# Byte probabilities for two heads in four, transposed in pairs and set apart by GpSimd

### What is the reference?

```python
x = x + xattn(layernorm(x), ctx)   # below
x = x + ffn(layernorm(x))          # fp8 weights and activations

q, k = fq_sym(q * scale, axis=-1), fq_sym(k, axis=-1)   # integers -127..127 times a scale
v = fq_sym(v, axis=keys)
attn = softmax(einsum('bhqd,bhkd->bhqk', q, k))   # 16 heads, 2048 queries x 2048 keys
attn = fq_unsigned(attn, axis=-1)                 # integers 0..255 times a scale, per row
out = einsum('bhqk,bhkd->bhqd', attn, v)
out = transpose(out).reshape(B, N, C) @ Wp + bp
```

### Which lines change?

For heads 0 and 1 of each group of four (`paired`), ScalarE writes bytes instead of 16-bit words. Two keys, 128 apart, lie in one 16-bit word. The DMA transposes 1024 words instead of 2048 into a buffer `wordsT` of two places, and a GpSimd copy per head takes the two bytes of each word apart into `probT`, as 16-bit words, for TensorE to read as before. That is 128 copies of 2048 elements on each partition. TensorE waits for the copy in these heads, and the next transpose into a place of `wordsT` waits for the copy that empties it. GpSimd's other work is put in a new order around the copies, and the loads of the weights start sooner.

```diff
+PAIRED = (0, 1)
+        wordsT = sb("wordsT", [P, 2, NT // 2, P], U16)
+        bytes_out = prob[:, :, :].rearrange("p b k -> p (b k)").bitcast(U8).rearrange(
+            "p (b h c r e) -> p b h c e r", b=PBUF, h=2, r=P, e=2)
+        halves_out = probT[:, :, :, :, :].rearrange("p g j k q -> p (g j k q)").bitcast(U16).rearrange(
+            "p (g j c e q) -> p g j c e q", g=GROUPS_KEPT, j=GROUP, e=2, q=P)
+        word_bytes = wordsT[:, :, :, :].rearrange("p b c q -> p (b c q)").bitcast(U8).rearrange(
+            "p (b c q e) -> p b c e q", b=2, q=P, e=2)
+        def paired(T):
+            return T % GROUP in PAIRED
+        def pair_number(T):
+            return T // GROUP * len(PAIRED) + T % GROUP
@@ sync
-                    wait(sp, s_pv, G - GROUPS_KEPT + 1)
-                    sp.dma_start_transpose(probT[:, G % GROUPS_KEPT, j, :, :], probh[:, j, :]).then_inc(s_probT[j], 16)
+                    if paired(T):
+                        i = pair_number(T)
+                        wait(sp, s_split, i - 1)
+                        sp.dma_start_transpose(wordsT[:, i % 2, :, :], prob[:, j, 0:KEYS // 2]).then_inc(s_probT[j], 16)
+                    else:
+                        wait(sp, s_pv, G - GROUPS_KEPT + 1)
+                        sp.dma_start_transpose(probT[:, G % GROUPS_KEPT, j, :, :], probh[:, j, :]).then_inc(s_probT[j], 16)
@@ gpsimd
+                def split(G):
+                    for j in PAIRED:
+                        i = pair_number(GROUP * G + j)
+                        pool.wait_ge(s_probT[j], 16 * (G + 1))
+                        if j == 0:
+                            wait(pool, s_pv, G - GROUPS_KEPT + 1)
+                        nc.gpsimd.tensor_copy(halves_out[:, G % GROUPS_KEPT, j, :, :, :], word_bytes[:, i % 2, :, :, :]).then_inc(s_split, 1)
                 pool.wait_ge(s_bp, 16)
+                load_weights(0)
                 for t in range(NT):
-                    load_weights(2 * t)
+                    if t > 0:
+                        spread(t - 1)
                     if t + 1 < NT:
                         pool.wait_ge(s_qT, 2 * t + 2)
                         q_repeat(t + 1)
-                    if t > 0:
-                        spread(t - 1)
+                    split(NG * t)
                     round_weights(2 * t)
                     load_weights(2 * t + 1)
+                    split(NG * t + 1)
+                    round_weights(2 * t + 1)
+                    if t + 1 < NT:
+                        load_weights(2 * t + 2)
+                    split(NG * t + 2)
                     if t > 0:
                         store(t - 1)
-                    round_weights(2 * t + 1)
+                    split(NG * t + 3)
@@ tensor
-                            pe.wait_ge(s_probT[j], 16 * (G + 1))
+                            if paired(GROUP * G + j):
+                                pe.wait_ge(s_split, pair_number(GROUP * G + j) + 1)
+                            else:
+                                pe.wait_ge(s_probT[j], 16 * (G + 1))
@@ scalar
-                    nc.scalar.activation(prob[:, T % PBUF, u * BANK:(u + n) * BANK], banks(T, u, n), ACT.Exp,
+                    if paired(T):
+                        out = bytes_out[:, T % PBUF, 0, 2 * u:2 * (u + n), :, :]
+                        src = banks(T, u, n).rearrange("p (c e r) -> p c e r", e=2, r=P)
+                    else:
+                        out, src = prob[:, T % PBUF, u * BANK:(u + n) * BANK], banks(T, u, n)
+                    nc.scalar.activation(out, src, ACT.Exp,
```

More of the change, by code:

```diff
@@ L51 @@
 HB = H // 2
+KEYS = T
+PAIRED = (0, 1)
 ROUND = 12582912.0
@@ L508, in attention @@
         s_probT = [sem(f"prob_transposed{i}") for i in range(PBUF)]
+        s_split = sem("pairs_split")
+        bytes_out = prob[:, :, :].rearrange("p b k -> p (b k)").bitcast(U8).rearrange(
[4 more added lines that the diff above has]
+            "p (b c q e) -> p b c e q", b=2, q=P, e=2)
         s_qrep, s_qT, s_q3T = sem("q_repeated"), sem("q_transposed_in_psum"), sem("q_transposed")
```

### Where does the old version spend its time?

The page is one execution under the profiler, slowest core; times in us unless marked ns, Lnnn a source line. Parts: engine busy times, 40 slices in busy tenths (PEclk is TensorE's granted clock), DMA queues, the critical chain, the costliest instruction groups (busy, mean ns, idle before and its releaser), DMA issues. The chain is left out here.

```text
span 1312.6 us, 19771 instructions
## 1 busy us (share of the span) xinstructions
PE 1058.0 (81%) x6851; PEld 427.2 (33%) x6868; DVE 1071.2 (82%) x1932; ACT 859.7 (65%) x1449; POOL 599.0 (46%) x429
## 2 busy tenths in 40 slices
PE   8999977787777877788778876877777864699997
PEld 3444422233232332233233332323323222344443
DVE  4889988888888899888988888898888882667776
ACT  1121007877877777777777776777777772688886
POOL 1221616538475474846649475473766544000000
PEclk9999985565666657565565656556665675799999
DMA  8666218999999999999999999999999994800001
GB/s 256 129 153 147 77 48 164 182 183 182 191 181 170 176 192 175 174 184 185 185 178 179 190 183 170 171 179 179 180 182 185 168 198 78 320 1 33 33 0 64
DMA packets 596498, 203.67 MB, mean 155 GB/s; under 512 B 569264, under 2 KB 576432, under 8 KB 596400
## 3 DMA queue, kind: packets, MB, share of 16 engines
q1 hardware_dynamic: 587456, 177.51, 72.4%
q0 software_dynamic: 7936, 23.08, 6.6%
q10 hardware_dynamic: 1008, 1.84, 0.4%
HBM read 45.09 MB, written 14.68 MB: 46 GB/s over the span
## 5 line engine op out<-in xcount | busy, mean ns | idle before, releaser
L834 ACT ACTIVATE prob<-scores,bias,stats 128x1024 uint16<-128x1024 f32 (+2 forms) x512 | 612.2, 1200 | 219.2 <-DVE bias L784 218.4
L671 PE MATMUL scores<-k3T,q3T 96*128 96x512 bf16 x1024 | 466.6, 567 | 198.1 <-ACT prob L834 193.7
L773 DVE TENSOR_REDUCE least<-scores 128x1 f32<-128x1024 f32 (+1 forms) x256 | 291.6, 1139 | 6.5 <-PE scores L671 3.2
L780 DVE TENSOR_REDUCE least<-scores 128x1 f32<-128x512 f32 x256 | 176.5, 689 | 95.3 <-PE scores L671 93.0
L671 PEld LDWEIGHTS scores<-k3T,q3T 96*128 96x128 bf16 x1024 | 83.6, 113 | 477.8 <-ACT prob L834 431.8
L770 DVE TENSOR_REDUCE least<-scores 128x1 f32<-128x512 f32 (+1 forms) x256 | 194.1, 758 | 9.3 <-PE scores L671 8.7
L588 POOL TENSOR_SCALAR w_sig<-w_in 128x768 f32<-128x768 f32 x32 | 89.0, 2780 | 114.5 <-DMA x_scratch<-x 60.3
L631 PE MATMUL misc<-probT,vint 128*32 128x128 f16 x4096 | 130.5, 306 | 6.6 <-DMA probT<-prob 5.8
L631 PEld LDWEIGHTS misc<-probT,vint 128*32 128x32 f16 x4096 | 97.2, 137 | 105.6 <-issue 95.3
L784 DVE CUSTOM_DVE_ANT_0 moved<-least,stats 128x3 f32<-128x3 f32 x256 | 109.3, 427 | 9.0
L576 POOL DMA_DIRECT2D x_scratch<-x x16 | 8.7, 547 | 209.9 <-DVE x L754 194.0
(11 more groups left out here) (107 smaller groups left out, 1330.3 us busy)
## 6 DMA issues: line engine op xcount, KB each, us to landing
w_in<-in_L_ffn_w_gating_dram POOLq DMA_DIRECT2D x32, 256.0 KB, 5.9
x_in<-in_x_dram SPq DMA_DIRECT2D x16, 256.0 KB, 2.7
cols<-in_x_columns_dram SPq DMA_DIRECT2D x4, 1024.0 KB, 5.3
xres<-in_x_dram SPq DMA_DIRECT2D x16, 256.0 KB, 3.6
w_in<-in_L_ffn_w_linear_dram POOLq DMA_DIRECT2D x32, 128.0 KB, 6.3
probT<-prob SPq DMA_TRANSPOSE x256, 4.8
wg_scratch<-w_out POOLq DMA_DIRECT2D x32, 128.0 KB, 2.3
x_scratch<-x POOLq DMA_DIRECT2D x16, 256.0 KB, 4.5
```

The lines of the kernel that those rows point to most:

```text
L671: nc.tensor.matmul(banks(T, u, 1), q3T[0:PARTS * HD, h, :], k3T[0:PARTS * HD, h, u * BANK:(u + 1) * BANK], start=True, stop=True).then_inc ...
L773: nc.vector.tensor_reduce(least[:, T % 2, 1:2], banks(T, n, 3 - n), axis=AX_X, op=ALU.max, negate=True).then_inc(s_least, 1)
L780: nc.vector.tensor_reduce(least[:, T % 2, 2:3], banks(T, 3, 1), axis=AX_X, op=ALU.max, negate=True).then_inc(s_least, 1)
L834: nc.scalar.activation(prob[:, T % PBUF, u * BANK:(u + n) * BANK], banks(T, u, n), ACT.Exp, bias=bias[:, T % PBUF:T % PBUF + 1], scale=sta ...
```

### How long did it take before?

| what | value |
|---|---|
| median of three runs | 1320.31 us |
| the profiled execution | 1314.74 us, span 1312.6 us |
| attention stage in it | about 196 to 1090 us |
| PE, DVE, ACT, POOL busy | 1058.0, 1071.2, 859.7, 599.0 us |
| POOL busy between 600 and 665 us | 43.63 of 65 us |
| DMA transposes | 256, median 4.8 us from issue to landing |
| mean DMA share between 600 and 665 us | 0.99 |
| granted TensorE clock there | 0.61 of full speed |

### What was expected?

ScalarE waiting for VectorE's row bias was taken as the bound. Fewer transposed words gain about 0; copies delaying the bias add about 70 us, between 57 and 134: 1390 us, 1330 to 1470 eight times in ten.

### What happened to the run time?

Slower: a run takes 8.1% more time than it did.

The changed kernel takes 1425.82 us (median of 4 runs, 1424.80 to 1426.18). The kernel before took 1317.25 us beside it (1313.38 to 1324.82). The ratio is 1.0815, 95% interval 1.0761 to 1.0870: 8% slower. The profiled execution took 1424.8 us, with a span of 1422.7 us against 1312.6 us.

The account below looks back on a forecast made before the run.

Parts of the forecast that it names:

- Transposing fewer words gains nothing: Attention stage: transposes are outside the loop ScalarE waits on, so halving transposed words of two heads in four gains about 0.
- A copy takes 1.9 us: GpSimd: a copy of 2048 elements takes about 1.9 us at 0.84 ns per element plus 185 ns; 128 take 243 us.
- The copies hold up VectorE's bias: Attention loop: GpSimd's copies collide with VectorE's bias instruction, stretching it from 0.22 us, as in one 2.02 us case.
- 70 us, between 57 and 134: Attention loop: expected loss from VectorE waiting for the added copies, about 70 us, with nothing gained back.
- The lower figure: VectorE's wait: 243 us more GpSimd work at 0.23 us per microsecond costs about 57 us.
- The upper figure: VectorE's wait: two back-to-back copies, 3.8 us in a 3.45 us head, cost 2.1 us times 64 groups, 134 us.
- GpSimd has room, barely: GpSimd, attention stage: busy for 43.63 of 65 us, so it has room for the 243 us of copies, barely.
- The strongest other side: VectorE: only additions hold it up, not copies; with additions at better moments about 1300 us; faster by over 1%: 0.13.

Follow-up runs that it names:

- changed, short copies and a filler: Changed kernel with copies cut to 16 elements, plus an unread GpSimd instruction of about the full copy's length before each from the fourth group: 1334.29 us.

### Why was the prediction right?

The forecast was 1390 us (1330 to 1470), slower with a chance of 0.75. Measured were 1425.82 us, against 1317.25 us before. The direction, the mechanism and the range held; the size of one term was too small.

- **Transposing fewer words gains nothing: right.** ScalarE's exponentials waited for the row bias and for nothing else (218.4 of 219.2 us). With the copies cut to 16 elements and everything else of the change kept, the kernel took 1313.14 us against 1315.01 us for the kernel before, ratio 0.9988 (0.9964 to 1.0012), though the DMA share between 300 and 1000 us was 0.78 instead of 1.00. A full DMA row was no sign of a bound.
- **A copy takes 1.9 us: right.** From two older copies (1536 elements in 1474 ns, 512 in 615 ns) came 1.9 us for 2048 elements; the trace has 1898 ns. Bytes at a stride of two cost no more per element than these.
- **The copies hold up VectorE's bias: right, and the main cause.** The bias instruction reads two operands from SBUF, and all 68 that began while GpSimd ran one of these copies ended when a copy did, 66 of them stretched by it. It took 932 ns on average instead of 427, 129 us over 256 heads, and ScalarE's wait for it grew by 112 us; the span grew by 110 us. Counted in the trace, 72 bias instructions ended with a copy, and these were 114.5 us longer than 0.22 us each. Two runs show that this is the cause and not data that come late. With the bias replaced by an instruction with one input (the row's scale, cap and maximum left out), all copies in place, no bias took more than 159 ns and the kernel took 1307.66 us; up to about 16 us of the gain may be due to the new instruction being shorter by itself. With the copies made by GpSimd for nobody, on the kernel before in the new order, it took 1355.74 us against 1311.78 us with that order alone. The Trainium skill, page "SBUF — State Buffer", section "Who interferes with whom", says also that VectorE's `tensor_reduce` never contends on trn2; the one-input bias, 159 ns at most beside a GpSimd that was busy for 88% of the time, agrees.
- **70 us, between 57 and 134: the term that was mis-sized.** The kernel took 108.6 us more. The lower figure came from what a microsecond of GpSimd's older copies and additions together had cost (0.23 us), the upper from two copies back to back, 3.8 us long, met at a random moment in a head of 3.45 us. The forecast took a value near the lower one without a reason, although the new order puts both copies of a group directly after each other; that the time came out inside the range owes something to the range's width. What measured 114.5 us is the waiting for the copies, 0.48 us for each of their 240.6 us, twice the rate of the lower figure. The rest of the 129 us is not theirs: the waiting for GpSimd's other work was 68 us, and 53 us before. The trace of the kernel before could have told: the bias instructions that began under the two older kinds of copy were 17 us longer for 32 us of such copies, over 0.5 us each, some running on into the addition behind them. The rate of 0.23 us had mixed copies with additions, which cost less. The upper figure stands too high because it lets a bias meet every pair of copies to the end; in the trace 26 met both copies of a pair, and 46.4 us of the waiting lie behind the end of the first. Where GpSimd runs the second copy directly behind the first, a bias caught by the first ended only with the second (4.45 us at 620.12 us). With one wait put between the copies it ended with the first (2.61 us), and the kernel took 1399.74 us, about 26 us less.
- **GpSimd has room, barely: right, and it mattered only later.** In the changed kernel TensorE waited 0.2 us for GpSimd's copies. The issue of the transposes did wait for them, 76.8 us in all, but it did so for 73.9 us with copies of 16 elements too, where nothing was lost. When the bias no longer waited for the copies, TensorE did, for 51.7 us in all, and the time stopped at 1307.66 us instead of the 1240 to 1290 us expected of it. That the one is the reason for the other fits these waits and was not tested by itself.
- **The strongest other side, that copies don't hold VectorE up and the time falls to 1300 us: wrong** in its first half by the runs above. The new order of GpSimd's work, the other half, does gain a little by itself: 1311.78 us, ratio 0.9961 (0.9936 to 0.9986).

Three entries of VectorE's time show where each kernel gains and loses: the bias, the small copy within SBUF (`x_mv`), and the wait for the scores of the last maximum, each in us over the whole run. But for the last row, their sum changes as the span does, within 11 us.

| kernel | bias | small copy | wait for scores | sum | span |
|---|---|---|---|---|---|
| before | 109.3 | 2.7 | 93.0 | 205.0 | 1312.6 |
| before, GpSimd's new order alone | 128.0 | 2.7 | 74.9 | 205.6 | 1308.6 |
| new order and copies for nobody | 142.8 | 16.9 | 92.5 | 252.2 | 1353.0 |
| changed | 238.7 | 2.7 | 84.6 | 326.0 | 1422.7 |
| changed, a wait between the copies | 200.0 | 26.5 | 79.6 | 306.1 | 1402.7 |
| changed, copies of 16 elements | 120.0 | 5.2 | 83.2 | 208.4 | 1308.9 |
| changed, short copies and a filler | 116.5 | 12.6 | 97.5 | 226.6 | 1332.5 |
| changed, bias with one input | 40.0 | 14.2 | 126.4 | 180.6 | 1305.5 |

The last row departs most: its sum is 24.4 us below that of the kernel before, its span 7.1 us.

What stays open: why more of the bias instructions meet GpSimd's work in some runs than in others. With copies that nobody needs 44 ended with a copy (43.9 us) and the waits for the rest of GpSimd's work came to 43 us; in the changed kernel with a wait between the copies it was 60 (67.3 us) and 76 us. The times fit this: the first costs 44 us over the new order alone, the second about 80 (1399.74 against 1317.01 us). In all these runs VectorE's wait changes when the next bias comes, and so what of GpSimd's work it meets; which moments meet was not controlled, and no run separates that.

### What carries over to other kernels?

Before giving GpSimd a copy of SBUF data, look at which VectorE instructions read two SBUF operands (or copy within SBUF) and whether one of them lies in the loop: its mean length against its shortest (427 against 220 ns here) shows the waiting that is already there, and each new copy adds to it, most of all when copies follow each other without a gap. The one VectorE instruction with one input that was put in the bias's place, a `tensor_reduce`, never waited (159 ns at most), while a small one-input copy within SBUF did wait (up to 1886 ns); so it can be cheaper to change the instruction on the path than to move the copy, if the new form is one that passes. Take the price from instructions of the same form: here a microsecond of older copies had cost over 0.5 us, and one of copies and additions together 0.23 us. And a DMA row that is full is no bound as long as no engine on the path waits for a landing: with the copies cut to 16 elements it fell from 1.00 to 0.78, and nothing was gained.

### What did the runs show of the hardware that was not expected?

- Two GpSimd copies directly behind each other (3.74 us together) kept VectorE's two-input instruction waiting through both; with a wait between them (3.93 us together) it got in after the first. Counted over the whole trace, 26 instructions met both copies of a pair without the wait, and none with it.
- At 620.12 us of the changed kernel the bias had started 0.68 us before the copy did, while GpSimd was issuing a DMA, and still ended with the second copy. All six that began during this issue did so (4.34 to 4.45 us); with copies of 16 elements none of the nine that began there took over 0.3 us, so the copies hold them and not the issue. GpSimd's spans are rough in the profile, and no run shows how much of the 0.68 us is due to that.
- The form of GpSimd's instruction matters. With GpSimd's copies cut to 16 elements and a `tensor_scalar` of 464 fp32 elements from SBUF put before each, 1766 ns long and 122 times, the bias took 455 ns; a copy of 2048 bytes to 16-bit words, 1898 ns long, brought it to 932 ns. A bias that began in the first 0.3 us of the `tensor_scalar` was held until about 0.6 us after its start, later ones passed (51 of 60), while the copy held 66 of 68. Operation, type and number of elements differ at once between the two, and which of them decides was not separated. The Trainium skill, page "SBUF — State Buffer", section "Who interferes with whom", makes no such difference: by it every GpSimd instruction that reads SBUF contends with a two-input VectorE instruction, and the lock is exclusive. This measurement differs, and it decides.
- VectorE's small copy within SBUF, 169 ns undisturbed, waited for GpSimd's subtraction of two operands (1764 ns at most) and for its copies (1886 ns at most).
- ScalarE's exponentials took 1201 ns for 1024 elements written as bytes at a stride of two and 1199 ns as 16-bit words.
